# Reordering the opening of a layer-norm, attention and expert-gate kernel, with a new written order of its steps

## The chip, the core and the metric

The kernel runs on one core of a Trainium2 chip. The metric is the device time of one execution in microseconds (us); of several executions the median counts. A profiled execution gives, besides its own time, a trace with the start and the length of every instruction on TensorE (PE; its weight loads are PEld), VectorE (DVE), ScalarE (ACT), GpSimd (POOL) and the DMA queues that SyncE (SP) and ScalarE feed.

## What is computed

For x of shape 4 x 256 x 512 (fp32), 32 heads of 16:

```python
xn = layernorm(x)                                  # no scale, no shift
q, k, v = split(xn @ qkv_w + qkv_b)                # rotary embedding on q and k
s = softmax(causal(q k^T / 4)) v                   # per head, over 256 tokens
s = s @ out_w + out_b
logits = xn @ router_w.T                           # 4 experts, the best 2 kept
delta = sum_e gate_e * (xn A_e^T) B_e^T * 4        # rank 16 each
x = x + s * silu(delta)
```

## The kernel before

The four batches of 256 tokens are worked on one after the other, two tiles of 128 tokens each, and overlap: while the softmax of a batch runs, the projections of the next are already made. All four compute engines and SyncE walk the same list, ORDER, which plan (L77) makes of the text TURNS (L39 to L73); each engine does its own share of each step and waits on semaphores for the others. So the text fixes the order of the instructions in every queue. A word such as `row*2` takes the next two steps of that kind; `proj.b.t.c.j` names batch, tile, column group and quarter.

The steps that matter here:

- `ln_stats`, `ln_apply`: DVE takes mean and variance of a tile (L617, L618), POOL the reciprocal root (L396, L400), DVE makes xn (L622). For tile 1 of batch 0 POOL first waits for the first xn (L399).
- `xt`: PE transposes xn into one of three PSUM banks called misc_bank (L797); ACT copies it to x_hi, rounded to the fp32r format (L482); DVE subtracts to get the rest x_lo (L627) and frees the bank.
- `weights i`: the i-th chunk of weights is loaded by SP into the space of `stack` (L318; 512 KB each for chunks 0 to 3, which are the q and k columns, 580 KB for 4 and 5, the v, expert and router columns; 6 and 7 are the output weights). ACT rounds it to w_hi (L475); the rest w_lo is taken by DVE for chunks 0 to 3 (L613), by POOL for 4 to 7 (L412).
- `proj.b.t.c.j`: x times the weights of column group c (0 is q, 1 is k, 2 and 3 are v, experts and router), in three products: quarters 0 and 1 are x_hi w_hi (L814, two matmuls each), quarters 2 and 3 are x_hi w_lo and x_lo w_hi (L816, L817, four each); q and k end with a bias matmul (L824). In batch 0 each quarter waits for its weight chunk (L809, L811). The first bias matmul also waits for `bias`, which ACT rounds (L468) and DVE splits (L604). For q and k DVE then makes both products of the rotary embedding (L639, L641) and frees the bank, and POOL adds them (L417).
- `qkt`, `mid`: PE transposes q or k (L830); ACT, DVE, ACT and POOL split it into three bf16 parts (L491, L673, L499, L425).
- `stack.b.u`: SP copies the parts of four heads into `stack`, which is the operand of the scores, in five DMAs (L345 four times, L348). The first waits until all parts of the batch are there and, in batch 0, until all raw weights have been read.
- `row`, `rmax`, `seed`: PE makes scores in row layout for the row maxima (L846) in one of two banks, DVE reduces them (L683), and ACT presets the bank for the row after next with the mask (L528). Two of three rows need such a seed.
- `msplit`, `mt`, `tt`, `pv`, `ov`: the maxima are split, transposed and added as operand rows; PE makes the transposed scores (L873), ACT the exponentials (L539), POOL the causal mask (L445), PE the product with v (L897).
- `otok`, `ctxt`, `wo`, `delta`, `gate_a`, `gate_b`, `gmt`: normalisation, output projection, expert path and store.

Ahead of the list PE runs eight rounds of four transposes of the identity (L784, NOPEN); POOL makes all constants (L378 to L389); ACT issues three loads of the bias and one of the rotary table, then loads its function table at its first copy.

Of the kernel before, what the change touches and what calls it, by code (L numbers as in the profile page):

```python
# [43 lines left out]
row*2 rmax*2 seed stack.0.2 proj.1.0.0.3 proj.1.1.0.0 row rmax seed stack.0.3 proj.1.0.2.01 row rmax msplit  # L44
ln_stats proj.1.1.0.12 row*2 rmax*2 proj.1.1.0.3 seed*2 stack.0.4 stack.0.5 proj.1.0.2.2 mt row rmax row rmax
proj.1.0.2.3 seed proj.1.1.2.01 row rmax seed proj.1.1.2.23 row rmax msplit tt proj.1.1.1.0 row rmax tt row rmax
seed proj.1.1.1.12 ln_apply seed mt row rmax tt*2 row rmax seed ln_apply proj.1.1.1.3 xt tt*2 row rmax row gmt
rmax tt seed stack.0.7 qkt*2 msplit tt mid tt proj.1.1.3.0 stack.0.6 proj.1.1.3.123 row*2 mid rmax*2 qkt*2 seed
tt seed mid*2 pv mt row rmax xt tt*2 row rmax seed proj.2.0.0.0 stack.1.0 stack.1.1 proj.2.0.0.123 proj.2.1.1.01
tt*2 row*2 ov rmax*2 msplit seed proj.2.1.1.2 ln_stats tt*2 ln_stats pv mt row rmax row seed ln_apply tt*2  # L50
proj.2.1.0.01 stack.1.2 stack.1.3 row rmax*2 seed ov proj.2.1.0.2 tt*2 row rmax seed row pv rmax seed tt*2 row
gate_a rmax msplit row ov rmax seed proj.2.1.1.3 tt row rmax tt proj.2.1.0.3 seed row stack.1.4 mt stack.1.5
proj.2.0.1.012 row rmax row rmax*2 seed proj.2.0.1.3 proj.2.1.2.0 row rmax seed msplit tt*2 row proj.2.1.2.12 tt
row pv stack.1.6 rmax*2 seed*2 mt row rmax row tt rmax seed proj.2.1.2.3 tt row rmax seed otok.0.0.0 tt
otok.0.0.1 ln_apply row rmax msplit tt stack.1.7 qkt row qkt ov tt mid tt rmax seed proj.2.0.2.0123
proj.2.0.3.0123 row rmax mid qkt*2 seed mid xt pv mid ov row rmax row rmax mt tt*2 stack.2.0 otok.0.1.0
otok.0.1.1 proj.2.1.3.01 seed proj.2.1.3.23 ctxt.0.0.0 row tt*2 rmax seed row rmax delta xt ctxt.0.0.1 pv msplit
tt*2 row rmax seed row mt proj.3.1.0.012 tt stack.2.1 row rmax tt wo.0.0.01 seed gate_b tt stack.2.2 row rmax
# [918 lines left out]
```

## Time and profile before

| | us |
|---|---|
| median of three runs | 227.78 (227.36 to 228.62) |
| the profiled execution's own time | 226.71 |
| its span, first to last instruction | 225.0 |
| PE busy | 208.8 (93%) |
| DVE, ACT, POOL busy | 162.5, 141.1, 127.2 |

The profiled execution spent 1.7 us outside its span and was 1.07 us faster than the median. In the rows further down, a row of the timeline gives start and length in us, engine, line, operation, what is written from what, shapes and a count; in brackets stands the idle time of the engine ahead of it and what ended it. Neighbouring instructions of one kind are merged.

### The profile page before, as it was taken

The page shows a single profiled execution, that of the slowest core. Times are in us where ns is not written, and L with a number is a line of the kernel's source. Part 1 is how long each engine was busy: PE and PEld are TensorE (multiplying, and loading weights), DVE is VectorE, ACT ScalarE, POOL GpSimd, SP SyncE. Part 2 cuts the span into 40 slices and gives each one's busy share as a digit, 9 for nine tenths or more (in the row PEclk, how much of TensorE's full clock was granted, in tenths as well). Part 3 has the DMA queues.
Part 4 walks back from the last instruction along what each step waited for, and adds up shares of the span by engine and source line. Part 5 has one row for each costly group of instructions (what it writes and reads, how often), then busy time and mean ns, then how long its engine had stood idle before and what let it go on. Part 6 is the DMA issues. An engine that isn't in the chain of part 4 may idle for free.

```text
span 225.0 us, 5580 instructions
## 1 busy us (share of the span) xinstructions
PE 208.8 (93%) x1920; PEld 168.7 (75%) x1920; DVE 162.5 (72%) x363; ACT 141.1 (63%) x279; POOL 127.2 (57%) x240
## 2 busy tenths in 40 slices
PE   7449999899999999899999999999999999999993
PEld 7437879778887766788996777787977788776672
DVE  6565565889895687887778978668898678683552
ACT  1680037254587769657987754798879676867620
POOL 7178267186457775655855373587753434666311
PEclk9956999999999999999999999999999999999999
DMA  6999000698980088886027888700687875110102
GB/s 200 374 363 311 10 0 0 94 118 112 115 121 13 5 114 121 109 128 102 3 32 113 112 128 136 99 8 3 90 149 112 145 102 77 47 51 2 51 0 93
DMA packets 14921, 22.30 MB, mean 99 GB/s; under 512 B 4258, under 2 KB 4514, under 8 KB 14894
## 3 DMA queue, kind: packets, MB, share of 16 engines
q1 hardware_dynamic: 13638, 21.56, 52.9%
q10 hardware_dynamic: 1256, 0.39, 0.7%
q8 instruction: 16, 0.26, 0.4%
q14 instruction: 11, 0.09, 0.1%
HBM read 7.01 MB, written 2.10 MB: 40 GB/s over the span
## 4 chain that ended last, share of the span: by engine, by line
PE 36%; SPq 27%; DMA 12%; ACT 10%; issue 5%; POOL 4%; DVE 3%; DVEq 0%; ACTq 0%
SPq L345 22%; DMA stack<-parts 5%; PE misc_bank L814 5%; DMA stack<-in_w_all 4%; POOL parts L425 4%; SPq L348 4%; PE o_bank L897 4%; PE t_bank L873 4%; PE misc_bank L816 4%; PE misc_bank L817 4%; PE row_bank L846 3%; DMA stack<-m_rows 3%; PE misc_bank L773 3%; ACT parts L491 3%; PE misc_bank L775 3%
## 5 line engine op out<-in xcount | busy, mean ns | idle before, releaser
L683 DVE TENSOR_REDUCE mx<-row_bank 128x4 f32<-128x512 f32 x96 | 63.1, 685 | 10.3 <-PE row_bank L846 10.2
L445 POOL TENSOR_SCALAR_AFFINE_SELECT probs<-probs 128x256 f32<-128x256 f32 (+1 forms) x96 | 45.6, 489 | 33.3 <-ACT probs L539 31.9
L539 ACT ACTIVATE probs<-t_bank 128x512 f32<-128x512 f32 x96 | 53.9, 600 | 13.8 <-PE t_bank L873 11.6
L528 ACT ACTIVATE row_bank<-row_seed 128x512 f32<-128x512 bf16 x64 | 38.4, 608 | 17.9 <-DVE mx L683 17.6
L816 PE MATMUL misc_bank<-w_lo,x_hi 128*128 128x512 f32 (+2 forms) x128 | 44.2, 356 | 0.0
L817 PE MATMUL misc_bank<-w_hi,x_lo 128*128 128x512 f32 (+2 forms) x128 | 42.7, 344 | 0.0
L846 PE MATMUL row_bank<-stack 96*128 96x128 bf16 x384 | 33.5, 220 | 2.3 <-DMA stack<-parts 1.8
L814 PE MATMUL misc_bank<-w_hi,x_hi 128*128 128x512 f32 (+2 forms) x128 | 32.5, 380 | 3.1 <-ACT x_hi L482 2.6
L873 PE MATMUL t_bank<-stack 99*128 99x256 bf16 (+1 forms) x256 | 31.9, 246 | 1.0 <-DMA stack<-m_rows 1.0
L417 POOL TENSOR_TENSOR qk_rot<-qk_rot,rope_sin_part 128x512 f32<-128x512 f32 x16 | 20.5, 1284 | 20.9 <-DVE rope_sin_part L641 20.9
L846 PEld LDWEIGHTS row_bank<-stack 96*128 96x128 bf16 x384 | 24.4, 98 | 8.7 <-issue 4.4
L814 PEld LDWEIGHTS misc_bank<-w_hi,x_hi 128*128 128x128 f32 x128 | 22.1, 202 | 6.2 <-ACT x_hi L482 3.0
L817 PEld LDWEIGHTS misc_bank<-w_hi,x_lo 128*128 128x128 f32 x128 | 24.1, 188 | 2.3
L816 PEld LDWEIGHTS misc_bank<-w_lo,x_hi 128*128 128x128 f32 x128 | 24.1, 188 | 2.4
L873 PEld LDWEIGHTS t_bank<-stack 99*128 99x128 bf16 x256 | 18.7, 97 | 7.9 <-issue 4.5
L897 PE MATMUL o_bank<-probs,v_ones 128*17 128x128 f32 (+1 forms) x512 | 23.9, 327 | 0.0
L425 POOL TENSOR_TENSOR parts<-part_rest,parts 128x512 bf16<-128x512 f32 x16 | 18.4, 1165 | 4.0 <-ACT parts L499 3.8
L897 PEld LDWEIGHTS o_bank<-probs,v_ones 128*17 128x17 f32 x512 | 13.2, 97 | 9.0 <-issue 1.3
L491 ACT ACTIVATE parts<-misc_bank 128x512 bf16<-128x512 f32 x16 | 8.9, 609 | 15.7 <-PE misc_bank L830 14.2
L454 POOL TENSOR_TENSOR fin<-fin,xs 128x512 f32<-128x512 f32 x7 | 9.0, 1286 | 13.6 <-DVE fin L757 13.6
L639 DVE TENSOR_TENSOR qk_rot<-misc_bank,rope_t 128x512 f32<-128x512 f32 x16 | 11.0, 690 | 7.7 <-PE misc_bank L824 7.4
L673 DVE TENSOR_TENSOR part_rest<-misc_bank,parts 128x512 f32<-128x512 f32 x16 | 10.6, 687 | 2.5 <-ACT parts L491 2.0
(110 smaller groups left out, 331.9 us busy)
## 6 DMA issues: line engine op xcount, KB each, us to landing
stack<-parts SPq DMA_DIRECT2D x64, 96.0 KB, 3.1
...
out<-fin SPq DMA_DIRECT2D x7, 256.0 KB, 2.7
...
probs<-in_w_out SPq DMA_DIRECT2D x2, 512.0 KB, 11.5
xs<-in_x SPq DMA_DIRECT2D x2, 256.0 KB, 2.6
```

What stands on the lines that cost most here:

```text
L345: sp.dma_start(stack[p0:p0 + D * terms, w, heads, :].rearrange("p h s -> p (h s)"), rows[:, part:part + terms, :, :].rearrange("p a h s -> ...
L425: pool.tensor_tensor(part_of(w, 2, t), rest, part_of(w, 1, t), ALU.subtract).then_inc(parts_ready, 1)
L445: pool.affine_select(out=own, in_=own, compare_op=ALU.is_ge, fill=0.0, base=0, pattern=[[0, heads], [1, P]], channel_multiplier=-1).then_i ...
L528: nc.scalar.activation(row_bank[n % 2][:, :], row_seed[:, :], ACT.Copy).then_inc(row_seeded, 1)
L539: nc.scalar.activation(probs[:, n % NPR, :], t_bank[n % 2][:, :], ACT.Exp, scale=SCALE).then_inc(exp_done, 1)
L683: dve.tensor_reduce(m[:, o:o + 4, (2, 0, 1)[i]], row_bank[n_ % 2][:, :].rearrange("p (h n) -> p h n", h=4), AX.X, ALU.max).then_inc(row_ma ...
L814: pe.matmul(bank, x_hi[:, t, k, :], w_hi[:, k, c0:c1], start=(k == 0), stop=False)
L816: pe.matmul(bank, x_hi[:, t, k, :], w_lo[:, k, c0:c1], start=False, stop=False)
L817: last = pe.matmul(bank, x_lo[:, t, k, :], w_hi[:, k, c0:c1], start=False, stop=(k == KC - 1 and c >= 2))
L846: last = pe.matmul(row_bank[n % 2][:, h * P:(h + 1) * P], stack[0:96, 0, 4 * u + h, t * P:(t + 1) * P], stack[0:96, 1, 4 * u + h, kb * P:( ...
L873: last = pe.matmul(bank[:, j, :], stack[0:99, 1, 4 * u + h, kb * P:(kb + 1) * P], stack[0:99, 0, 4 * u + h, q0:S], start=(j == 0), stop=Tr ...
L897: last = pe.matmul(o_bank[32 * h:32 * h + D + 1, j * S + kb * P:(j + 1) * S], v_ones[:, b % 2, kb, 8 * h + 2 * g + j, :], probs[:, n % NPR ...
```

## The change

1. TURNS is written anew. Both texts hold the same 727 steps. The new one puts both `ln_apply` and both `xt` of batch 0 ahead of all weight chunks but the first, starts the projections between the chunks, and moves steps by some us of work through the whole list.
2. NOPEN goes from 8 to 5: 20 transposes of the identity instead of 32.
3. DVE, not ACT, makes x_hi of the first tile; the new semaphore xh_first says so to PE and DVE.
4. POOL makes pick_rows, ident_b and row_seed behind the `ln_stats` of tile 1 of batch 0, not ahead of the list.
5. SP waits for chunk 0 to land before it issues chunk 2, and for chunk 1 before chunk 3.
6. ACT does a copy of one column at its very start, before it issues its loads.

```diff
 TURNS = """
-ln_stats*2 weights*2 ln_apply*2 weights*4 xt ln_stats xt proj.0.1.0.0 ln_stats proj.0.0.1.0 ln_apply*2
-proj.0.1.0.1 bias proj.0.0.1.1 proj.0.0.0.01 proj.0.0.1.2 bias proj.0.1.0.23 proj.0.0.0.23 proj.0.0.1.3
-proj.0.1.1.012 seed proj.0.1.1.3 qkt*2 mid*2 proj.0.1.3.0123 qkt proj.0.0.3.01 experts qkt mid proj.0.0.3.23 mid
-proj.0.0.2.0123 xt ln_stats proj.0.1.2.0 stack.0.0 stack.0.1 proj.0.1.2.123 xt gate_a gate_b proj.1.0.1.01
-proj.1.0.3.012 proj.1.0.0.01 proj.1.0.3.3 row rmax weights row weights rmax proj.1.0.1.23 seed*2 proj.1.0.0.2
...
+ln_stats*2 ln_apply*2 weights xt*2 proj.0.1.0.0 weights*2 bias*2 weights*2 proj.0.1.0.1 proj.0.0.0.01
+proj.0.1.1.0 proj.0.1.0.23 proj.0.0.0.23 weights proj.0.0.1.01 proj.0.1.1.1 proj.0.0.1.23 proj.0.0.3.0
+proj.0.1.1.23 proj.0.0.3.1 ln_stats proj.0.0.3.23 qkt*2 mid*2 ln_apply qkt*2 proj.0.1.3.01 mid proj.0.1.3.23
+proj.0.0.2.0123 mid xt proj.0.1.2.0 ln_stats*2 proj.0.1.2.123 seed gate_a proj.1.0.1.01 proj.1.0.0.0 stack.0.0
+weights*2 ln_apply proj.1.0.1.2 proj.1.0.3.0 stack.0.1 proj.1.0.0.1 proj.1.0.1.3 row*2 stack.0.2 rmax seed
...
-    NOPEN = 8
+    NOPEN = 5
...
+        def wait_x_hi(eng, step):
+            if nth[step]:
+                eng.wait_ge(xh_ready, nth[step])
+            else:
+                eng.wait_ge(xh_first, 1)
...
+                if i in (2, 3):
+                    sp.wait_ge(w_in[i - 2], 16)
                 sp.dma_start(raw, source[:, k:k + 2, :]).then_inc(w_in[i], 16)
...
             masked(ident, 1.0, ALU.is_equal, -1, 1).then_inc(ident_ready, 1)
-            link(pool.memset(pick_rows[:, :, :].bitcast(F32), 0.0))
-            ...
-            masked(ident_b, 1.0, ALU.is_equal, -1, 1).then_inc(masks_ready, 1)
-            link(pool.memset(row_seed[:, :], 0.0))
...
                     if (b, t) == (0, 1):
+                        link(pool.memset(pick_rows[:, :, :].bitcast(F32), 0.0))
+                        ...
+                        masked(ident_b, 1.0, ALU.is_equal, -1, 1).then_inc(masks_ready, 1)
+                        link(pool.memset(row_seed[:, :], 0.0))
                         ...
...
+            act.wait_ge(act_primed, 1)
+            nc.scalar.activation(rsum[:, 1, 0:1], rsum[:, 0, 0:1], ACT.Copy)
             act.wait_ge(bias_zeroed, 1)
...
-                if kind == "xt":
+                if kind == "xt" and nth[step]:                      # ScalarE
...
+            dve.memset(rsum[:, 0, 0:1], 0.0).then_inc(act_primed, 1)
             dve.memset(bias_raw, 0.0).then_inc(bias_zeroed, 1)
...
                 if kind == "xt":                                    # VectorE
-                    dve.wait_ge(xh_ready, nth[step] + 1)
+                    if nth[step] == 0:
+                        wait_misc_full(dve, step)
+                        dve.tensor_copy(x_hi[:, t, :, :], misc(step)[:, :].rearrange("p (k n) -> p k n", k=KC)
+                                        ).then_inc(xh_first, 1)
+                    wait_x_hi(dve, step)
```

## Rows read from the trace of the kernel before

**Rows 1.** The page: busy time, share of the span and instructions of each engine.
```profile
PE 208.8 (93%) x1920; PEld 168.7 (75%) x1920; DVE 162.5 (72%) x363; ACT 141.1 (63%) x279; POOL 127.2 (57%) x240
```

**Rows 2.** Busy time by stretch; the first line names the columns.
```profile
core 0: us, PE busy (x) PEld busy (x) DVE busy (x) ACT busy (x) POOL busy (x), PEclk, DMA share, GB/s
0.00:16.45 16.45, 8.87 (x40) 7.86 (x41) 9.85 (x18) 8.88 (x10) 8.85 (x26) 0.84 0.90 309
16.45:21.50 5.05, 5.05 (x12) 4.00 (x13) 2.89 (x7) 0.96 (x2) 4.88 (x6) 0.52 1.06 343
39.30:66.40 27.10, 25.98 (x199) 21.46 (x198) 24.02 (x58) 13.62 (x26) 14.19 (x22) 1.00 0.84 112
```

**Rows 3.** What PE waited for from 21.5 us on: us, times, longest.
```profile
PE row_bank L846 <- DMA stack<-parts: 1.8, 3, 0.8
...
PE row_bank L846 <- ACT row_bank L528: 0.4, 1, 0.4
```

**Rows 4.** Timeline of PE.
```profile
1.57 6.66 PE L784 MATMUL row_bank<-ident 128*128 128x128 f32 x32 [1.57 <-POOL ident L375]
11.49 2.34 PE L797 MATMUL misc_bank<-ident,xn 128*128 128x128 f32 x8 [3.26 <-DVE xn L622]
16.45 5.25 PE L814 MATMUL misc_bank<-w_hi,x_hi 128*128 128x512 f32 x12 [2.62 <-ACT x_hi L482]
21.55 0.39 PE L816 MATMUL misc_bank<-w_lo,x_hi 128*128 128x512 f32 x1
24.33 0.40 PE L824 MATMUL misc_bank<-bias_rows,pick_rows 128*128 128x512 f32 x1
30.81 1.04 PE L830 MATMUL misc_bank<-ident,qk_rot 128*128 128x128 f32 x8
45.05 0.62 PE L846 MATMUL row_bank<-stack 96*128 96x128 bf16 x8 [0.74 <-DMA stack<-parts]
```

**Rows 5.** Timeline of ACT, with its copies of weights and x.
```profile
7.23 1.06 ACT L475 ACTIVATE w_hi<-stack 128x1024 fp32r<-128x1024 f32 x1 [1.05 <-DMA stack<-in_w_all]
8.57 1.06 ACT L475 ACTIVATE w_hi<-stack 128x1024 fp32r<-128x1024 f32 x1 [0.28 <-DMA stack<-in_w_all]
14.25 1.17 ACT L475 ACTIVATE w_hi<-stack 128x1160 fp32r<-128x1160 f32 x1 [0.30 <-DMA stack<-in_w_all]
15.33 1.07 ACT L482 ACTIVATE x_hi<-misc_bank 128x512 fp32r<-128x512 f32 x2
```

**Rows 6.** Timeline of DVE.
```profile
4.95 0.18 DVE L618 BATCH_NORM_AGGREGATE ln_mv<-ln_st 128x2 f32<-128x6 f32 x1
12.57 2.36 DVE L613 TENSOR_TENSOR w_lo<-stack,w_hi 128x1024 fp32r<-128x1024 f32 x2
15.94 0.69 DVE L627 TENSOR_TENSOR x_lo<-misc_bank,x_hi 128x512 fp32r<-128x512 f32 x1 [1.01 <-ACT x_hi L482]
```

**Rows 7.** Timeline of POOL.
```profile
5.28 0.23 POOL L396 TENSOR_SCALAR ln_ve<-ln_mv 128x1 f32<-128x1 f32 x1
5.59 0.57 POOL L400 TENSOR_TENSOR ln_rs<-ln_ve,neg_half 128x1 f32<-128x1 f32 x1
```

**Rows 8.** POOL's L412: duration ns min/median/max, first and last start us.
```profile
L412 POOL TENSOR_TENSOR w_lo<-stack,w_hi x2: 2724/3088/3451, 14.0 to 17.4; 128x1160 fp32r<-128x1160 f32 x2
```

**Rows 9.** SP's queue: issues in the timeline, then issue to landing by tile.
```profile
1.70 3.67 SPq L318 DMA_DIRECT2D stack<-in_w_all  x6
39.28 2.58 SPq L345 DMA_DIRECT2D stack<-parts  x4
...
xs<-in_x SPq DMA_DIRECT2D x2, 256.0 KB, 2.6
```

**Rows 10.** The page's groups of DVE's row maxima and ACT's seeds.
```profile
L683 DVE TENSOR_REDUCE mx<-row_bank 128x4 f32<-128x512 f32 x96 | 63.1, 685 | 10.3 <-PE row_bank L846 10.2
L528 ACT ACTIVATE row_bank<-row_seed 128x512 f32<-128x512 bf16 x64 | 38.4, 608 | 17.9 <-DVE mx L683 17.6
```

More of the change, by code:

```diff
@@ L44 @@
[L44 to L58, printed above, removed]
@@ L59 @@
-gate_a row stack.2.5 stack.2.3 tt rmax*2 seed*2 proj.3.1.0.3 wo.0.0.23 row*2 rmax msplit rmax ctxt.0.1.1 tt*2
-proj.3.0.1.01 proj.3.0.0.01 row seed rmax seed ov row rmax proj.3.0.1.23 row mt row rmax*2 seed*2 proj.3.0.0.23
-ctxt.0.1.0 tt row pv rmax msplit ov tt*2 stack.2.4 row*2 rmax proj.3.1.1.012 rmax seed*2 row rmax stack.2.6 tt
-mt row rmax proj.3.1.1.3 seed tt*2 row rmax seed stack.2.7 pv tt*2 row rmax msplit qkt*2 tt*2 row*2 mid*2
-proj.3.0.2.0123 rmax ov tt rmax qkt*2 seed*2 pv mid*2 stack.3.0 tt otok.1.0.0 row*2 mt rmax*2 tt delta wo.0.1.0
@@ new lines @@
+proj.1.1.2.01 seed*2 row rmax msplit proj.1.1.2.23 row*2 proj.1.1.1.0 rmax*2 seed*2 proj.1.1.1.1 ln_apply
+proj.1.1.1.2 mt row ln_stats proj.1.1.0.0 rmax row*2 rmax*2 seed*2 proj.1.1.1.3 proj.1.1.0.1 row rmax msplit row
+rmax tt ln_apply tt proj.1.1.0.2 tt*2 row stack.0.6 rmax proj.1.1.0.3 seed row seed mt tt rmax row rmax tt seed
+proj.1.0.2.012 row rmax seed proj.1.0.2.3 xt tt*2 row rmax stack.0.7 msplit experts qkt*2 tt proj.1.1.3.0 row
+proj.1.1.3.123 mid*2 row rmax xt qkt*2 seed mid*2 pv rmax seed tt*2 row ln_stats*2 mt proj.2.1.0.01 ov
@@ new lines @@
+proj.2.1.0.2 proj.2.0.0.0 rmax row rmax tt proj.2.1.0.3 proj.2.1.1.01 row seed row rmax*2 msplit stack.1.0
+gate_b tt seed tt pv ov tt*2 stack.1.1 row rmax row mt proj.2.0.0.12 proj.2.1.1.2 seed stack.1.2 rmax seed
+gate_a row rmax tt ln_apply proj.2.0.0.3 row*2 rmax*2 tt*2 seed*2 proj.2.1.1.3 proj.2.0.1.01 tt*2 row*2 rmax
+msplit rmax pv seed tt row tt rmax seed row rmax proj.2.0.1.2 mt tt stack.1.3 row rmax row rmax seed
+proj.2.0.1.3 ov proj.2.1.2.012 seed row rmax tt*2 stack.1.4 row pv row rmax seed msplit rmax tt seed row rmax tt
@@ new lines @@
+proj.2.1.2.3 mt stack.1.5 otok.0.0.0 row*2 ln_apply rmax*2 tt*2 otok.0.0.1 gmt proj.2.0.3.01 seed*2
+proj.2.0.3.23 ov row rmax stack.1.7 qkt*2 mid proj.2.1.3.0123 mid tt*2 stack.1.6 row*2 rmax*2 qkt*2 proj.2.0.2.0
+seed*2 msplit mid*2 stack.2.0 proj.2.0.2.123 otok.0.1.0 row tt row tt rmax*2 xt*2 seed pv mt tt ov gate_b row
+rmax tt stack.2.1 row rmax msplit otok.0.1.1 ctxt.0.0.1 proj.3.1.0.012 tt*2 seed proj.3.1.0.3 tt mt tt stack.2.2
+row rmax pv seed ctxt.0.0.0 tt*2 stack.2.4 ov row*2 rmax*2 delta wo.0.0.012 stack.2.3 seed row rmax tt row rmax
@@ new lines @@
+seed*2 pv stack.2.5 row rmax row tt*2 rmax seed wo.0.0.3 ctxt.0.1.0 ctxt.0.1.1 tt*2 row*2 rmax*2 seed
+proj.3.0.1.012 proj.3.0.0.01 msplit row tt stack.2.7 stack.2.6 mt rmax seed gate_a row rmax seed proj.3.0.0.2
+proj.3.0.1.3 proj.3.0.0.3 ov tt*2 row rmax msplit row rmax proj.3.1.1.0 seed proj.3.1.1.123 row rmax row rmax
+tt*2 qkt*2 otok.1.0.0 pv seed mid row*2 rmax mid mt qkt*2 seed mid tt proj.3.0.2.0123 tt row rmax*2 msplit seed
+delta wo.0.1.0 mid tt*2 gmt row rmax row rmax seed*2 stack.3.0 wo.0.1.1 ov wo.0.1.23 ctxt.1.0.0 tt*2 row rmax
@@ new lines @@
+row rmax proj.3.1.3.012 gate_b seed proj.3.1.3.3 row rmax mt pv tt row rmax seed tt otok.1.1.0 otok.1.1.1
+stack.3.1 otok.1.0.1 row ov tt*2 rmax row rmax delta stack.3.2 seed*2 proj.3.0.3.0 msplit proj.3.0.3.123 tt
+stack.3.3 row rmax tt row rmax ctxt.1.0.1 delta seed mt row pv row rmax seed rmax msplit ov tt*2 stack.3.4 gmt
+row*2 rmax seed rmax seed stack.3.5 wo.1.0.01 tt row wo.1.0.2 rmax row tt rmax seed row rmax seed wo.1.0.3
+ctxt.1.1.1 ctxt.1.1.0 tt row*2 mt rmax*2 msplit tt pv tt row otok.2.0.0 ov tt stack.3.6 seed rmax seed mt
@@ new lines @@
+wo.1.1.01 stack.3.7 gate_a tt*2 row rmax row rmax seed wo.1.1.23 ctxt.2.0.0 row tt*2 row rmax seed pv tt*2 row
+rmax row rmax*2 msplit proj.3.1.2.0123 ov seed otok.2.1.0 seed tt*2 row rmax otok.2.0.1 ctxt.2.0.1 tt row rmax
+tt mt seed pv tt*2 gate_b otok.2.1.1 ov row*2 rmax*2 delta*2 tt*2 msplit wo.2.0.0123 mt tt ctxt.2.1.0 tt pv ov
+tt ctxt.2.1.1 tt wo.2.1.01 tt*2 wo.2.1.23 tt*2 gmt pv tt*2 ov otok.3.0.0 delta*2 otok.3.0.1 pv ov ctxt.3.0.0
+otok.3.1.0 ctxt.3.1.0 otok.3.1.1 ctxt.3.0.1 wo.3.0.01 ctxt.3.1.1 wo.3.0.23 wo.3.1.0123
```

28 lines of the change are left out of this document (10 added, 18 removed).

## The prediction, made before the changed kernel ran

> **What bounds the kernel now.** The busy shares come first [rows 1]: TensorE is at 93%, no other engine above 75%. A mean over stages can hide a slow opening, so the same times by stretch come next [rows 2]. Two things are to be seen there. Up to 16.45 us TensorE did 8.87 us of work, and none of it was a projection: 32 opening transposes that keep it awake and 8 transposes of xn [rows 4]. In the next 5.05 us it did twelve matmuls at a mean granted clock of 0.52, that is, at 1.2 GHz. From then on it is dense: 25.98 of 27.10 us in the stretch in which SyncE issues the first batch's stack [rows 2]. The view of waits agrees: after 21.5 us TensorE's longest account is 1.8 us for `stack` [rows 3]. So from 16.45 us to the last output projection the end is set by how early TensorE gets through its fixed list, and a microsecond won in the opening is won at the end unless a later wait eats it.
>
> To compare openings I use one figure, the dense start: the time at which TensorE would have had to begin the projections at full clock, without a wait, to be where it was. One 512-column matmul costs (24.33 - 21.55) / 12 = 0.232 us at 2.4 GHz and 5.25 / 12 = 0.437 us at the low clock [rows 4]. Twelve were done by 21.55, so the dense start of before is 21.55 - 12 x 0.232 = 18.8 us.
>
> **Why it began so late.** The chain runs backwards from 16.45. TensorE waited 2.62 us for x_hi; ScalarE rounded x at 15.33, right behind the sixth weight chunk at 14.25 [rows 4, 5], because the list has all six chunks ahead of `xt`. The chunks came from 7.23 us on, some 1.4 us apart, as fast as the transfers landed. x itself had been ready long before: VectorE had the second tile's mean at 5.13 us [rows 6].
>
> **The new opening, step by step.** The loads of x don't move. GpSimd needs 0.88 us per tile from mean to root (5.28 to 6.16) [rows 7]; its 3.8 us of constants no longer stand ahead of that. Tile 0: mean at about 4.4, root at 5.3, xn (0.55 us) once VectorE is through with tile 1's mean, at 5.9. Tile 1: GpSimd's second root waits for the first xn, so it takes 5.9 to 6.6; xn is there at 7.2. TensorE has done its 20 transposes by 1.57 + 20 x 0.208 = 5.7 [rows 4]. The first xt takes it from 6.0 to 7.0, the second to about 8.3 (1.0 us for four). ScalarE rounds tile 1 until 8.9 (0.54 us) [rows 5]; the first projection quarter uses tile 1 and starts at 9.0.
>
> Weights: chunk 0 landed at 7.2 and chunk 1 at 8.5 [rows 5]. With chunks 2 to 5 held back they should land no later, perhaps 1 us earlier; both are hidden, since ScalarE is busy with chunk 0 until at most 8.3 and with tile 1 until 8.9. Chunk 1 is rounded by 10.0, chunk 2 by 11.1, the bias by 11.7, chunk 3 by 12.7, chunk 4 by 14.1, each 1.06 us (0.63 for the bias, 1.17 for chunk 4). VectorE then has: w_lo 0 (1.22, until 8.8), x_hi of tile 0 (a PSUM copy of this size doesn't occur on VectorE; the subtraction beside it takes 0.69 [rows 6], bounds 0.5 to 0.7, I take 0.65), two x_lo of 0.65, w_lo 1, w_lo 2, the bias split 0.65, w_lo 3: x_lo of tile 1 at 10.9, w_lo 1 at 12.1, bias at 14.0, w_lo 3 at 15.2.
>
> TensorE: two matmuls at 9.0, then from 10.05 without a gap, 0.437 us each at the low clock. The order asks for tile 0's x_hi at 10.9 (there at 9.5), chunk 2 at 12.7, x_lo at 13.5, the bias behind 15 (14.0). Everything is there in time as long as the clock is low. When does it rise? It was 4.85 us behind the start of dense work before (16.45 to about 21.3) [rows 2, 4], so I take 14.9. By then 2 + 4.85 / 0.437 = 13.1 matmuls are done, the dense start is 14.9 - 13.1 x 0.232 = 11.9: **6.9 us earlier**. Bounds: the opening transposes stayed at 0.208 us each, against (1.04 - 0.28) / 7 = 0.109 later, for nearly all of 6.66 us [rows 4]; a rise 6.7 us after 10.05 gives 12.5, 6.3 us earlier. If the clock never falls, the bias and the bank of the first projection limit, and it comes to 8.3 us.
>
> **Down to the first scores.** GpSimd takes chunk 4's w_lo from 14.1 (3.05, the mean) [rows 8], two rotary sums of 1.3, then chunk 5's until 24.0, just when TensorE wants it. That leaves the last `qkt` at 27.9 against 35.7, with four `mid` on GpSimd behind it: parts at 32.5 against 39.28, when SyncE began its stack [rows 9]. The first scores came 5.8 us after that [rows 4, 9], so now at 38.3: **6.8 us earlier**, which agrees with the dense start. Ahead of these scores the new list has 25.0 us of TensorE work, the old one 24.8: three more quarters of proj.1.0.1 and one less of other kinds, 0.3 us to the good. SyncE's issues (3.2 us for the four heads of a `stack` step: 39.28 to 42.5), counted against TensorE's work up to the row that wants them, leave the same margins in all batches, within 2 us, in both lists.
>
> **The rest of the list.** Both hold the same 727 steps. One cover differs: a seeded row must wait for its bank's maximum and seed, 0.69 + 0.61 us [rows 10] and some 0.6 for the row's own end and the hand-offs, 1.9 in all (1.2 without a seed). The old list falls short of that in TensorE work between a row and the next but one at 5 places, by 0.7 us together; the new one at 12, by 2.1. That costs up to 1.4, most of it while SyncE's issues are the slower side anyway: I take 1.1, bounds 0 to 2. Masks to `pv`, maxima to `mt`, `mt` to `tt` keep at least 1.8, 2.8 and 3.0 us. The closing steps are nearly the same: no change.
>
> **At nothing:** the early table load (ScalarE idled 1.05 us ahead of chunk 0 [rows 5]; without that cover 1.3 us); the moved constants, first needed by the bias matmul after 15 us and done by 11.5; the store of v_bias, second x and output weights, which all stand behind the paced chunks in SyncE's queue and are asked for after 25 us. The pacing itself: x took 2.6 us for 256 KB from issue to landing [rows 9], at 350 GB/s another 256 KB is 0.7, so chunk 2, issued between 6.5 and 7.2, lands between 9.8 and 10.6, before ScalarE wants it at 10.0, or 0.6 after. Chunks 3 to 5 follow at most 0.9 late. Bounds 0 to 0.9, taken as 0.2.
>
> **The sum.** -6.8 for the first scores, -0.3 for less work left, +1.1, +0.2, rounded: -6.0 on the profiled execution's 226.71, that is 220.7. The median of before lies 1.07 above that execution, so 227.78 - 6.0 = 221.8.
>
> **Rivals.**
> 1. VectorE and GpSimd in each other's way. GpSimd's w_lo of chunk 4 took 3.45 us, chunk 5's 2.72 [rows 8]: the first started at 14.03, while VectorE's own w_lo ran until 14.93 [rows 6], and was 0.73 longer. The Trainium skill (SBUF — State Buffer, "Who interferes with whom") says that a VectorE operation with two SBUF inputs and a GpSimd operation that reads SBUF exclude each other, and that the one that starts first keeps the port; by that rule, the trace agrees here. In the new opening VectorE's w_lo 3 and GpSimd's w_lo 4 both want to start at 14.0 to 14.1. If GpSimd is first, VectorE's stands until 16.8 and ends at 18.0, the first rotary products end at 19.4 and not 17.5, and the bank for proj.0.0.1, wanted at 18.2, comes 1.2 late; the rotary sums and chunk 5 go the same way, about 2 us at the first scores. Then 223.8. For it: the two times. Against: VectorE's predecessor is only 0.1 late in my count. Chance 0.2.
> 2. The front gain is not kept: first scores come early, but SyncE's 26 us of issues for batch 0 now meet less projection work at the right places, and half is given back as waits for `stack`: 227.78 - 3 = 224.8. Against: the equal margins. Chance 0.1.
> 3. The opening doesn't do what it says: something else in the in-order queues holds tile 1 until the later chunks, say the paced chunks land 3 us late each. Then TensorE starts densely at 16, and the time stays within 1 us of 227.8. Chance 0.07.
> 4. Slower: the hand-off of seeded rows. If the tighter rows cost TensorE 0.15 us more at each of the 64 seeds [rows 10], that is 9.6 us against 6.9 won: 230.5. It decides from 0.11 us per seed on. For it: 17.9 us of ScalarE's idle time ends with a row maximum [rows 10]. Against: TensorE lost only 0.4 us to seeds before [rows 3]. Chance 0.07.
> 5. The clock stays up from the opening transposes, and the opening gives 8.3: 220.0 at best, 219 with a hand-off that costs nothing. Chance 0.1.
>
> **Numbers.** My forecast has 0.46. The range goes from 218.8 (a gain of 9) to 226.0 (rival 2 with part of rival 1). A measurement can tell about 0.5%, 1.1 us, from no change. Faster by more: forecast, 1, 2 and 5, 0.86; within: 0.07; slower: 0.07.
>
> **What the changed profile should show.** The first L814 near 9.0 us and no gap above 0.5 us behind 10.1; granted clock at 1.0 from about 15; the second `xt` ending near 8.3; chunk 2 rounded by 11.1 to 11.7; SyncE's first stack issue near 32.5 and the first row near 38.3; TensorE's waits after 21.5 us below 6.5 us in sum (4.5 before, of which [rows 3] show the largest; with 10 or more the forecast is wrong). The forecast is wrong if the first stack issue comes after 35, or if it comes at 32 and the end doesn't follow.

## The result and the profile after

The changed kernel takes 222.07 us (220.34 to 223.0), the kernel before 227.58 beside it: a ratio of 0.9752, with a 95% interval of 0.9711 to 0.9793. The profiled execution of the changed kernel is a long one of its kind: 223.0 us with a span of 221.2. The same kernel was run once more (called "changed again" below), and its profiled execution took 220.74 us with a span of 219.0. Both traces are used, because what differs between them is instructive.

The page of the changed kernel: the span, the busy times and the granted clock in 40 slices of 5.53 us.

```profile
span 221.2 us, 5558 instructions
...
PE 208.0 (94%) x1908; PEld 165.5 (75%) x1908; DVE 163.3 (74%) x365; ACT 140.0 (63%) x279; POOL 126.5 (57%) x240
...
PEclk9859999999999999999999999999999999999999
```

The busy times of the engines are those of [rows 1] within 1.1 us (the weight loads, PEld, have 3.2 us less, with twelve transposes fewer), so next to no work has gone; 3.8 us of span have. The clock line (9 is 90% or more of full speed) departs from full in the opening alone: half in the third slice, full again behind it. The timeline tells what stands there. PE first, then ACT, DVE, POOL and SP's queue, changed kernel:

```profile
1.57 4.53 PE L804 MATMUL row_bank<-ident 128*128 128x128 f32 x20 [1.57 <-POOL ident L387]
9.75 5.08 PE L834 MATMUL misc_bank<-w_hi,x_hi 128*128 128x512 f32 x10 [1.64 <-ACT x_hi L496]
...
16.33 0.40 PE L836 MATMUL misc_bank<-w_lo,x_hi 128*128 128x512 f32 x1
...
26.95 1.86 PE L850 MATMUL misc_bank<-ident,qk_rot 128*128 128x128 f32 x12
29.02 0.66 PE L850 MATMUL misc_bank<-ident,qk_rot 128*128 128x128 f32 x4 [0.21 <-DVE part_rest L693]
...
41.12 0.62 PE L866 MATMUL row_bank<-stack 96*128 96x128 bf16 x8 [1.14 <-DMA stack<-parts]
...
8.15 1.06 ACT L489 ACTIVATE w_hi<-stack 128x1024 fp32r<-128x1024 f32 x1 [5.86 <-DMA stack<-in_w_all]
9.11 0.58 ACT L496 ACTIVATE x_hi<-misc_bank 128x512 fp32r<-128x512 f32 x1
12.15 1.06 ACT L489 ACTIVATE w_hi<-stack 128x1024 fp32r<-128x1024 f32 x1 [1.52 <-DMA stack<-in_w_all]
15.03 1.06 ACT L489 ACTIVATE w_hi<-stack 128x1024 fp32r<-128x1024 f32 x1 [1.30 <-DMA stack<-in_w_all]
...
10.44 0.68 DVE L644 CAST x_hi<-misc_bank 128x512 fp32r<-128x512 f32 x1
16.11 1.23 DVE L628 TENSOR_TENSOR w_lo<-stack,w_hi 128x1024 fp32r<-128x1024 f32 x1 [0.81 <-ACT w_hi L489]
31.14 0.69 DVE L693 TENSOR_TENSOR part_rest<-misc_bank,parts 128x512 f32<-128x512 f32 x1 [1.12 <-POOL parts L437]
32.25 0.69 DVE L693 TENSOR_TENSOR part_rest<-misc_bank,parts 128x512 f32<-128x512 f32 x1 [0.42 <-POOL parts L437]
...
17.76 2.73 POOL L424 TENSOR_TENSOR w_lo<-stack,w_hi 128x1160 fp32r<-128x1160 f32 x1 [5.98 <-ACT w_hi L489]
32.57 2.30 POOL L437 TENSOR_TENSOR parts<-part_rest,parts 128x512 bf16<-128x512 f32 x2 [0.42 <-ACT parts L513]
...
34.89 2.58 SPq L357 DMA_DIRECT2D stack<-parts  x4
```

The projections begin at 9.75 us and not at 16.45, ten of them at half speed: 5.08 us. The first row of scores comes at 41.12 against 45.05 [rows 4], and the span ends 3.8 us earlier. What was won at the first row, 3.9, is what is won at the end. Behind it TensorE waits about as little as before: 5.0 us in sum from 18 us on. These are the two longest of its waits there, and the one for a row maximum (us, times, longest):

```profile
PE row_bank L866 <- DMA stack<-parts: 1.6, 3, 1.1
PE t_bank L893 <- DMA stack<-m_rows: 1.0, 2, 0.6
...
PE row_bank L866 <- DVE mx L703: 0.3, 1, 0.3
```

"Changed again", the same lines of its timeline:

```profile
8.70 4.31 PE L834 MATMUL misc_bank<-w_hi,x_hi 128*128 128x512 f32 x10 [0.69 <-ACT x_hi L496]
12.84 0.40 PE L836 MATMUL misc_bank<-w_lo,x_hi 128*128 128x512 f32 x1
...
38.55 0.62 PE L866 MATMUL row_bank<-stack 96*128 96x128 bf16 x8 [1.11 <-DMA stack<-parts]
...
6.33 1.06 ACT L489 ACTIVATE w_hi<-stack 128x1024 fp32r<-128x1024 f32 x1 [4.04 <-DMA stack<-in_w_all]
```

Here chunk 0 landed at 6.33 and not 8.15, the projections began 1.05 us earlier, and the first row came 2.6 us earlier. By the dense start of the prediction: in the first trace some 14 matmuls were done by 16.33, so 16.33 - 14 x 0.232 = 13.1; in the second 10 by 12.84, so 12.84 - 10 x 0.232 = 10.5. The forecast was 11.9, between them. From the first row to the end it is 221.2 - 41.1 = 180.1 us in the one and 219.0 - 38.55 = 180.4 in the other, 225.0 - 45.05 = 179.9 before. So in these three traces the gain and its spread are made ahead of the first row, and the rest moves as one block.

Two readings go with the 2.6 us. The first is where the clock comes back; windows of the changed kernel (columns as in [rows 2]; the third column from the end is the granted clock, the last is GB/s):

```profile
7.50:8.00 0.50, 0.50 (x4) 0.37 (x4) 0.00 (x0) 0.00 (x0) 0.39 (x3) 1.00 0.32 100
8.00:8.50 0.50, 0.11 (x2) 0.00 (x0) 0.00 (x0) 0.35 (x1) 0.39 (x3) 1.00 0.16 57
9.50:10.00 0.50, 0.25 (x1) 0.26 (x2) 0.50 (x1) 0.50 (x2) 0.42 (x1) 0.50 0.38 102
16.00:16.50 0.50, 0.50 (x3) 0.40 (x2) 0.39 (x1) 0.08 (x1) 0.00 (x0) 0.68 1.06 285
```

and of "changed again":

```profile
12.00:13.00 1.00, 1.00 (x5) 0.82 (x4) 1.00 (x2) 0.00 (x0) 0.00 (x0) 0.80 0.99 365
```

In the first trace the granted clock is at 1.00, 2.4 GHz, until shortly before the projections begin (1.00 still at 8.5), at 0.50, 1.2 GHz, when they start, and back at about 16.3; in the second it is back between 12 and 13. The second reading is the last column: while chunk 0 was still not there, with two chunks in flight, the transfers had run down to 100 GB/s, and to 57 in the half microsecond in which it landed. Why chunk 0 came at 8.15 in one execution and at 6.33 in the other, no row shows. The holding back of the later chunks isn't needed for such a spread: in the kernels further down that leave it out, ScalarE took chunk 0 between 5.87 and 7.97.

### The profile page after: what moved, and what is told of

It is laid out like the page before. It is cut to its first block, busy times and chain, and to the rows that moved or that the text cites. A ratio compares the mean times of both kernels' runs of the same rounds, so it can differ in the third digit from the quotient of the medians.

```text
span 221.2 us, 5558 instructions
## 1 busy us (share of the span) xinstructions
PE 208.0 (94%) x1908; PEld 165.5 (75%) x1908; DVE 163.3 (74%) x365; ACT 140.0 (63%) x279; POOL 126.5 (57%) x240
## 4 chain that ended last, share of the span: by engine, by line
PE 35%; SPq 32%; DMA 10%; ACT 8%; POOL 5%; issue 4%; DVE 3%; ACTq 0%; DVEq 0%
SPq L357 26%; DMA stack<-parts 6%; SPq L360 5%; POOL parts L437 5%; PE misc_bank L834 4%; PE misc_bank L836 4%; PE misc_bank L837 4%; PE o_bank L917 4%; PE t_bank L893 4%; DMA stack<-in_w_all 3%; PE row_bank L866 3%; ACT parts L513 3%; ACT parts L505 2%; PE misc_bank L793 2%; PE misc_bank L795 2%
## 5 line engine op out<-in xcount | busy, mean ns | idle before, releaser
L542 ACT ACTIVATE row_bank<-row_seed 128x512 f32<-128x512 bf16 x64 | 38.2, 607 | 12.7 <-DVE mx L703 11.5
L837 PE MATMUL misc_bank<-w_hi,x_lo 128*128 128x512 f32 (+2 forms) x128 | 43.2, 348 | 0.0
L866 PE MATMUL row_bank<-stack 96*128 96x128 bf16 x384 | 34.0, 219 | 2.2 <-DMA stack<-parts 1.6
L834 PE MATMUL misc_bank<-w_hi,x_hi 128*128 128x512 f32 (+2 forms) x128 | 33.1, 379 | 2.6 <-ACT x_hi L496 2.2
L893 PE MATMUL t_bank<-stack 99*128 99x256 bf16 (+1 forms) x256 | 32.2, 247 | 1.0 <-DMA stack<-m_rows 1.0
L834 PEld LDWEIGHTS misc_bank<-w_hi,x_hi 128*128 128x128 f32 x128 | 21.9, 199 | 7.3 <-ACT x_hi L496 1.9
L693 DVE TENSOR_TENSOR part_rest<-misc_bank,parts 128x512 f32<-128x512 f32 x16 | 10.5, 685 | 4.6 <-ACT parts L505 2.9
L489 ACT ACTIVATE w_hi<-stack 128x1024 fp32r<-128x1024 f32 (+1 forms) x6 | 6.6, 1095 | 9.4 <-DMA stack<-in_w_all 9.4
```

Source lines behind the costliest of these rows:

```text
L542: nc.scalar.activation(row_bank[n % 2][:, :], row_seed[:, :], ACT.Copy).then_inc(row_seeded, 1)
L834: pe.matmul(bank, x_hi[:, t, k, :], w_hi[:, k, c0:c1], start=(k == 0), stop=False)
L837: last = pe.matmul(bank, x_lo[:, t, k, :], w_hi[:, k, c0:c1], start=False, stop=(k == KC - 1 and c >= 2))
L866: last = pe.matmul(row_bank[n % 2][:, h * P:(h + 1) * P], stack[0:96, 0, 4 * u + h, t * P:(t + 1) * P], stack[0:96, 1, 4 * u + h, kb * P:( ...
L893: last = pe.matmul(bank[:, j, :], stack[0:99, 1, 4 * u + h, kb * P:(kb + 1) * P], stack[0:99, 0, 4 * u + h, q0:S], start=(j == 0), stop=Tr ...
```

## The experiments

Times are medians; the ratio is against the kernel before on the same chip, with its 95% interval.

**Which part makes the gain.** Four kernels: one part undone, or one alone. The changed kernel without the pacing:

```diff
-                if i in (2, 3):
-                    sp.wait_ge(w_in[i - 2], 16)
```

> The changed kernel without SyncE's two waits (part 5 undone); all else as changed. Theory: holding chunks 2 to 5 back cost the opening its supply. In the changed kernel chunk 0 landed at 8.1 us, chunks 2 to 5 at 12.1, 15.0, 16.5 and 18.0, against 7.2, 9.9, 11.2, 12.8 and 14.2 before, and GpSimd ran from 17.8 to 28.2 us without a gap on w_lo and rotary sums, so the parts came at 34.9. Without the waits the landings should fall back to those of before, GpSimd should start near 14.1, the first stack issue should come 1.5 to 2.5 us earlier, and the time should be 219.5 to 221. Rival: the waits give chunks 0 and 1 the transfer engines for themselves; without them chunk 1 comes later and the start of the projections moves by a microsecond: 222 to 223.5.

Measured: 222.99 us, 0.981 [0.9765, 0.9855], a miss. In its trace chunk 3 was back at 11.81 and the first row at 38.99, 2.1 us ahead of the first trace of the changed kernel, but the median is no lower. The kernel before with nothing but the new list:

```diff
 TURNS = """
-ln_stats*2 weights*2 ln_apply*2 weights*4 xt ...
+ln_stats*2 ln_apply*2 weights xt*2 proj.0.1.0.0 ...
```

> The kernel before with the new list alone (32 opening transposes, constants first on GpSimd, ScalarE rounds both tiles, no paced chunks). Theory: the order is what brings the gain, since it alone takes x out from behind six weight chunks. Constants first cost 0.7 us on the way to x, 32 transposes hold TensorE until 8.2, so the second transpose of x ends near 10.2, ScalarE rounds it at 10.8 and chunk 1 at 11.9; TensorE is dense from 12, 2 us later than in the changed kernel, but chunks 2 to 5 come 2 to 4 us earlier. Expected 222 to 224. Rival: the order doesn't work without the other parts; the opening gains less than half and the time is 225 to 227.

Measured: 221.16 us, 0.9749 [0.9707, 0.9791]. The changed kernel with the old list (the same hunk reversed):

> The changed kernel with the old list: parts 2 to 6 without part 1. Theory: x_hi of tile 1 still stands behind six chunks on ScalarE, and these land up to 3.8 us later because of the pacing: sixth chunk at 18.0, first projection matmul near 19 to 20 against 16.45, and the time 229 to 231, slower than before. Rival: the small parts bring a gain of their own (x ready earlier, constants out of the way): 224 to 226.

Measured: 229.52 us, 1.0127 [1.0079, 1.0174]. And the new list with the pacing alone added to the kernel before:

> The kernel before with the new list and the two waits of SyncE, nothing else. Theory: in the two profiles the waits moved chunks 2 to 5 back by 2 to 3 us and the first row maximum by 2.1 us, so this should be 1 to 2 us slower than the list alone (221.2): 222 to 223. Rival: the medians (222.1 with the waits, 223.0 without) are right that the waits help or do nothing: 220.5 to 221.5.

Measured: 221.46 us, 0.972 [0.9669, 0.977]: the 1 to 2 us that the pacing was expected to cost are not there.

The list alone gives the whole gain: 0.9749 beside 0.9752. The other five parts on the old list make the kernel 1.3% slower, and its first projections show where a part of that begins:

```profile
17.28 5.33 PE L833 MATMUL misc_bank<-w_hi,x_hi 128*128 128x512 f32 x12 [4.21 <-ACT x_hi L495]
```

In the old list all six chunks stand ahead of `xt`, so the late paced chunks hold x_hi: 17.28 against 16.45 [rows 4]. (Its first row is 1.2 us late, and 0.7 us more is lost behind that, which no run explains.) In the new list only chunk 0 stands there, and the same lateness costs nothing that the medians can tell (221.46 beside 221.16, intervals on top of each other). GpSimd's constants, the fewer transposes, VectorE's x_hi and the early table load are absent from the list-only kernel, and it is no slower. Which of the list's many moves makes the gain no run separates, since the list was changed as a whole; that it is the x chain is read from the traces, where the first projection starts 6.6 to 7.8 us earlier and the changed kernel takes as long behind the first row as the kernel before.

The list-only kernel keeps all 32 opening transposes, and its granted clock did not fall:

```profile
8.00:16.00 8.00, 7.04 (x36) 5.41 (x34) 7.45 (x10) 7.31 (x9) 2.03 (x3) 1.00 1.05 378
```

The same stretch of the kernel with the pacing added has 1.00 too. So the low clock of the changed kernel comes in with its smaller parts; the run with added transposes below points to part 2, the fewer transposes, though no run undoes that part by itself.

The trace of the list-only kernel holds a surprise at its end. Its first row came at 38.42, as in "changed again", but its span is 220.8 and not 219.0: of the 6.6 us won at the first row 2.4 are given back behind it. PE and ACT, from its timeline, and PE's waits from 199 us on:

```profile
38.42 0.62 PE L847 MATMUL row_bank<-stack 96*128 96x128 bf16 x8 [1.12 <-DMA stack<-parts]
...
207.00 0.60 ACT L575 ACTIVATE fin<-misc_bank 128x512 f32<-128x512 f32 x1 [1.53 <-DMA out<-fin]
...
PE misc_bank L907 <- DVE fin L751: 1.2, 1, 1.2
```

TensorE waited 1.2 us for VectorE's `fin`, that for ScalarE's tanh, and that for the store of the output tile two before, whose buffer it uses. It is taken up below.

**The run of the changed kernel again,** with no edit, for the spread between executions.

> The changed kernel itself once more, on the same chip as the others of this call. Theory: 222.1 as before, with a spread of some 2.5 us whose cause lies ahead of the first scores: when the clock rises (mean granted clock 0.983 to 0.996 over its runs) and when the chunks land. A profile near 220.5 should then show the first row maximum some 2 us earlier than the 41.6 of the first profile and the same distance from there to the end (179.7 us). Rival: the spread comes from the body, and the distance from the first row maximum to the end varies as much as the time.

Measured: 222.14 us (220.25 to 223.03), 0.9752 [0.9695, 0.9809]; its profile is the second one above.

**Does the clock cost what the dense start says?** Twelve transposes of the identity more, four behind the first `xt` and eight behind the second, so that TensorE isn't idle ahead of the projections:

```diff
+            open_rows(NOPEN)
...
+                    if nth[step] == 0:                  # behind xt
+                        open_rows(1)
+                    if nth[step] == 1:
+                        open_rows(2).then_inc(row_opened, 1)
```

> The changed kernel with twelve more transposes of the identity: four behind the first transpose of x and eight behind the second, where TensorE stood idle from 6.5 to 7.4 and from 8.1 to 9.75 us. Theory: the granted clock fell to 0.5 at 9.5 us because TensorE had been idle, and rose only at 16.3; with the holes filled it stays at 1.0 or comes back by 11 to 13 us. The matmuls of the opening then wait for chunks, so the gain is smaller than the 3 us that the low clock cost: 220.5 to 221.5, and the spread between runs (220.3 to 223.0) shrinks. Rival: the opening waits for chunks 2 to 5 and GpSimd in any case and the clock changes nothing: 222.

Measured: 221.88 us, 0.9742 [0.9688, 0.9796]. A window, and six matmuls in it:

```profile
10.00:12.00 2.00, 1.36 (x6) 0.83 (x6) 1.97 (x4) 0.91 (x2) 1.80 (x6) 1.00 0.87 244
...
11.38 1.89 PE L841 MATMUL misc_bank<-w_hi,x_hi 128*128 128x512 f32 x6 [0.31 <-DVE x_lo L647]
```

The clock stays at 1.00, and the median doesn't move by more than its interval: 1.36 us of work in 2.00, where at the low clock there was no gap. TensorE at full speed waits for its operands instead. Rival 5 of the prediction, the clock staying up, is what this kernel does, and it doesn't bring the 2 us. Something smaller may be there: from ScalarE's start on chunk 0 (7.68) to the first row (39.44) it took 31.8 us, against 33.0 and 32.2 in the two traces of the changed kernel; the medians can't tell this from nothing.

The same without the pacing, so that the chunks are there:

```diff
-                if i in (2, 3):
-                    sp.wait_ge(w_in[i - 2], 16)
```

> The changed kernel with the twelve extra transposes and without SyncE's two waits. Theory: with the clock up (0.999 in the run with the extra transposes alone) TensorE's opening is bound by the chunks, and without the waits these come 1 to 3 us earlier; the first row maximum should start near 38.5 us against 39.9 (extra transposes alone), 39.4 (no waits alone) and 41.6 (changed kernel), and the time should be 220 to 220.8. Rival: the order alone already gave 221.2, and what is won ahead of 39 us is lost behind it: 221 to 222.

Measured: two groups, 221.52, 222.3 and 222.91 us, and 225.95, 226.23 and 226.45; the ratio, 0.9759, counts the lower group alone. The expected 220 to 220.8 was missed, and the two groups are what the next experiments are about. The profiled execution, 222.3, belongs to the lower one; DVE and POOL where chunks 3 and 4 are split:

```profile
14.47 1.22 DVE L625 TENSOR_TENSOR w_lo<-stack,w_hi 128x1024 fp32r<-128x1024 f32 x1
...
14.55 3.72 POOL L421 TENSOR_TENSOR w_lo<-stack,w_hi 128x1160 fp32r<-128x1160 f32 x1 [2.60 <-ACT w_hi L486]
```

This is rival 1 of the prediction, all but a tie: VectorE began 0.08 us before GpSimd, and GpSimd's subtraction took 3.72 us, where it takes 2.73 alone. The changed kernel without the pacing shows the same near-tie in its trace: 14.49 and 14.52, GpSimd's 3.79 long.

**Who comes first on the two engines.** The kernel above with chunk 5's split given to VectorE as well:

```diff
-                if kind == "weights" and step[2] >= 4:                # GpSimd
+                if kind == "weights" and step[2] in (4, 6, 7):
...
-                if kind == "weights" and step[2] < 4:                 # VectorE
+                if kind == "weights" and step[2] in (0, 1, 2, 3, 5):
```

> The same kernel as e5 with the w_lo of chunk 5 on VectorE instead of GpSimd. Theory: GpSimd is the last to release the parts; in the changed kernel it ran from 17.8 to 28.2 us without a gap, 2.7 us of it on chunk 5 between the rotary sums. Moved to VectorE (1.2 to 1.4 us, where it stood idle for 2.2 us ahead of the third rotary product), the third rotary sum needn't wait; first stack issue 1 to 1.5 us earlier than in e5, time 219 to 219.8. Rival: TensorE is dense there and sets the last qkt itself: no change against e5.

Measured: 223.93 us (220.34 to 226.68), a miss. The profiled execution was the longest, 226.68:

```profile
14.76 3.74 DVE L625 TENSOR_TENSOR w_lo<-stack,w_hi 128x1024 fp32r<-128x1024 f32 x1
43.33 1.29 DVE L700 TENSOR_REDUCE mx<-row_bank 128x4 f32<-128x512 f32 x2 [0.18 <-PE row_bank L870]
...
14.69 2.74 POOL L421 TENSOR_TENSOR w_lo<-stack,w_hi 128x1160 fp32r<-128x1160 f32 x1 [2.44 <-ACT w_hi L486]
```

Now GpSimd was first, by 0.07 us. It took its 2.74, and VectorE's took 3.74 and not 1.22: it ends when GpSimd's has ended and 1.07 more. The first row maximum came at 43.33; in the kernel of the two groups it came at 39.00. Next, the same kernel of two groups with the tie taken out, VectorE first:

```diff
+                    if i == 4:
+                        pool.wait_ge(w_lo_done[3], 1)
```

> The kernel of e5 (twelve extra transposes, SyncE's waits taken out) with one wait more: GpSimd starts chunk 4's w_lo only when VectorE's w_lo of chunk 3 is done. Theory: e5 fell into two groups, 221.5 to 222.9 and 225.9 to 226.5, because these two operations became ready within 0.1 us of each other (14.47 and 14.55) and the one that started second stood until the first was through; where GpSimd was first (seen in the profile of e6: 14.69 against 14.76) VectorE's took 3.74 us, not 1.22, and the first row maximum came 4.3 us later. With the wait VectorE is always first: all runs 220.5 to 223, none near 226. Rival: the two groups come from something else on the chip, and runs near 226 occur here too.

Measured: 221.19 us (220.24 to 222.49), 0.9725 [0.9683, 0.9767]; no run near 226. Its trace:

```profile
13.46 1.22 DVE L627 TENSOR_TENSOR w_lo<-stack,w_hi 128x1024 fp32r<-128x1024 f32 x1
...
14.82 2.72 POOL L423 TENSOR_TENSOR w_lo<-stack,w_hi 128x1160 fp32r<-128x1160 f32 x1 [3.33 <-DVE w_lo L627]
```

And the other way about, GpSimd first by force: GpSimd signals right ahead of its split, and VectorE waits for that ahead of its own.

```diff
+                    if i == 4:
+                        pool.memset(turn[:, :], 0.0).then_inc(turn_taken, 1)
...
+                    if i == 3:
+                        dve.wait_ge(turn_taken, 1)
```

> e5 with the opposite wait: VectorE starts chunk 3's w_lo only after GpSimd has done one small memset right ahead of its w_lo of chunk 4, so that GpSimd is always first. Theory: VectorE's operation then takes 3.7 us instead of 1.2 in every run, and all runs are 225 to 227, as the slow group of e5. Rival: the order of the two doesn't matter, and the runs are spread as in e5 or near 222.

Measured: 224.59 us (223.21 to 225.93), 0.9885 [0.9834, 0.9936], a little below the 225 to 227 expected.

```profile
14.02 3.65 DVE L630 TENSOR_TENSOR w_lo<-stack,w_hi 128x1024 fp32r<-128x1024 f32 x1 [0.60 <-POOL turn L423]
...
13.87 2.71 POOL L424 TENSOR_TENSOR w_lo<-stack,w_hi 128x1160 fp32r<-128x1160 f32 x1
```

The pair shows the price: the order of two instructions, kept up by a wait in either kernel and by one small memset in the second, makes 224.59 out of 221.19, and the intervals lie apart (0.9683 to 0.9767, 0.9834 to 0.9936). That the upper group of the two-group kernel is this collision is argued from it and not shown: no run of that group was profiled, and its slowest runs lie 1.9 us above the median of the forced kernel; the upper group also had a mean clock of 0.991 to 0.992 against 0.996 to 1.0.

**The wait at the end.** The kernel with VectorE first, and three output buffers instead of two:

```diff
-                act.wait_ge(stored[f % 2], 16 * (f // 2))
+                act.wait_ge(stored[f % 3], 16 * (f // 3))
```

> e9 with three buffers for the output tile instead of two. Theory: in the new list the last tile's tanh on ScalarE waits for the store of the tile two before it, issued only some 3 us earlier; that store landed late in e2 and e5, TensorE waited 1.2 and 1.5 us for the bank, and 1.3 us were lost between the sixth store and the end. With a third buffer there is nothing to wait for: 0 to 1.3 us faster than e9, 0.6 on average, and the distance from the first row maximum to the end 179.5 to 180.3. Rival: the wait was an accident of those two profiles; no difference.

Measured: 221.62 us, 0.975 [0.9707, 0.9793], beside 221.19 without it: a miss. TensorE's waits in its trace, the longest from 20 us on and the longest in the last 22 us:

```profile
PE t_bank L899 <- DMA stack<-m_rows: 2.5, 4, 1.1
...
PE misc_bank L932 <- ACT o_t L563: 0.4, 1, 0.4
```

No wait for VectorE's `fin` is left, but the trace of the kernel without the edit has none either: it stood in three other traces (1.2 us in the list-only kernel, 1.0 with the pacing added, 1.5 in the kernel of two groups) and in neither of the changed kernel. So at most some executions pay it, and whether the third buffer saves them these runs can't tell. On this kernel, chunk 5's split on VectorE once more, now without the tie:

> e10 with chunk 5's w_lo on VectorE. Theory: with the collision excluded the shorter GpSimd queue shows; GpSimd is the last to release the parts, first stack issue up to 1.3 us earlier than in e10, time 219 to 220.5, the best of all. Rival: TensorE, dense from 11 us, sets the last qkt: the same as e10 within 0.3 us.

Measured: 221.04 us (219.74 to 222.47), 0.9722 [0.9678, 0.9767].

```profile
17.53 2.54 DVE L627 TENSOR_TENSOR w_lo<-stack,w_hi 128x1160 fp32r<-128x1160 f32 x1
...
31.43 2.57 SPq L354 DMA_DIRECT2D stack<-parts  x4
```

GpSimd had one subtraction of 2.7 us less, and the expected 219 to 220.5 was missed. SyncE began its first stack at 31.43; without the edit it was 33.07, but there ScalarE had taken chunk 0 at 7.97 and not 6.41. Counted from that it is 25.0 against 25.1 us: nothing. GpSimd's queue doesn't set that time. None of these versions lies below the changed kernel by more than the intervals (the lowest are 221.04, 221.16 and 221.19).

**What the spread hangs on.** The six traces of kernels with added transposes and no pacing, side by side (us): when ScalarE starts on chunk 0, the first row, and the difference; then the span from the first row on.

| kernel | chunk 0 | first row | difference | behind it |
|---|---|---|---|---|
| transposes added, no pacing | 7.44 | 38.56 | 31.1 | 181.9 |
| the same, chunk 5 on VectorE, GpSimd first in the trace | 7.74 | 42.89 | 35.2 | 182.0 |
| VectorE first | 6.42 | 37.68 | 31.3 | 180.8 |
| the same, three output buffers | 7.97 | 39.30 | 31.3 | 182.1 |
| the same, chunk 5 on VectorE | 6.41 | 37.62 | 31.2 | 180.4 |
| GpSimd first | 5.87 | 40.49 | 34.6 | 181.5 |

The rows for the third and the fourth line:

```profile
6.42 1.06 ACT L488 ACTIVATE w_hi<-stack 128x1024 fp32r<-128x1024 f32 x1 [4.13 <-DMA stack<-in_w_all]
37.68 0.62 PE L872 MATMUL row_bank<-stack 96*128 96x128 bf16 x8 [1.09 <-DMA stack<-parts]
...
7.97 1.06 ACT L488 ACTIVATE w_hi<-stack 128x1024 fp32r<-128x1024 f32 x1 [5.68 <-DMA stack<-in_w_all]
39.30 0.62 PE L872 MATMUL row_bank<-stack 96*128 96x128 bf16 x8 [1.13 <-DMA stack<-parts]
```

Where VectorE was first, the first row stands 31.1 to 31.3 us behind the landing of chunk 0, whatever the edit: the spread ahead of the first row is that landing. Where GpSimd was first it is 3.4 and 3.9 us more, the price of the order. In the two traces of the changed kernel 1.8 of the 2.6 us are the landing, and 0.8 goes with the clock. Behind the first row the time is not the same everywhere either, 180.4 to 182.1 here; of that the waits for `fin` are a part, and the rest is open.

## Why the prediction came out right

**The cause.** It put the gain on the order of the list, the x chain ahead of the chunks, and on nothing else. The list-only kernel gives it all, and the traces place it ahead of the first row; the mechanism was right. The sizes of several steps were not, and some of the closeness is luck.

**The x chain.** Forecast: second `xt` done at 8.3, x_hi at 8.9, first projection at 9.0. Measured: 7.45 + 0.66 = 8.1 for the `xt`, and 9.75 and 8.70 for the first projection. The identity transposes ended at 1.57 + 4.53 = 6.1 and not 5.7, but those of xn were cheaper than in my sum (0.66 us for four, not 1.0; the granted clock was 1.00). VectorE's x_hi took 0.68, as reckoned (0.65). In the first trace ScalarE was the late one: chunk 0 landed at 8.15, its copy ended at 9.2, and x_hi stood behind it. I had written that this landing is hidden as long as the copy is done by 8.3; that cover was gone here, and it cost the 0.75 us.

**The clock and the dense start.** Forecast: rise at 14.9, dense start 11.9, bounds 12.5 and 8.3 us. Measured: 16.3 and 13.1, then 12 to 13 and 10.5. So the bound on the late side was too narrow by 0.6 us, and the middle was right only as a middle: I had taken the one delay that the trace of before showed, 4.85 us, as if it were fixed, and the two traces show that it is not. The late bound has two faults of its own. Its sum gives 12.7, not 12.5 (10.05 + 6.7 - 17.3 x 0.232). And it took the slow opening transposes for a sign of the low clock, which the rows don't bear out; the kernel before, and the one with added transposes:

```profile
2.00:8.00 6.00, 6.00 (x32) 5.99 (x30) 2.69 (x10) 2.05 (x2) 3.72 (x13) 1.00 0.98 319
...
7.86 1.04 PE L805 MATMUL row_bank<-ident 128*128 128x128 f32 x8
```

The opening ones ran at a granted clock of 1.00 throughout, and the same transposes at the same clock took 1.04 us for eight behind the second `xt`. What slows those of the opening is open.

**The pacing: mis-sized.** "Chunks 3 to 5 follow at most 0.9 late" does not hold. ScalarE took chunk 3 at 15.03 and 13.12 in the two traces, where it took it at 11.24 before; chunk 2 at 12.15 and 9.99 against 9.96; chunk 5 at 17.98 and 16.09 against 14.25 [rows 5]. Chunks 3 to 5 are 1.8 to 3.8 us later than before. I had reckoned a lone transfer by 350 GB/s; with two in flight the rate fell to 100 and then 57 GB/s (windows above) by the time that SyncE was let past its wait. The term of 0.2 in the sum did no harm all the same: between the first projection and 21 us no wait of TensorE for a chunk shows in either trace, and with the list alone the pacing moved the median by 0.3 us, less than the intervals.

**Down to the first scores: mis-sized by 1.3 us.** From the dense start to the first stack I put 20.6 us (11.9 to 32.5). It was 34.89 - 13.1 = 21.8 and, in "changed again", 32.43 - 10.5 = 21.9. Half of the excess stands ahead of the end of the last `qkt`: 29.68 and 27.19, 16.6 and 16.7 us behind the dense start and not 16.0. The other half is from there to the first stack: 5.2 us in both, not the 4.6 of 27.9 to 32.5. The new list runs the four `qkt` of batch 0 in one go, 26.95 to 29.7. Their `mid` steps go from ScalarE to VectorE, back to ScalarE and to GpSimd through two `part_rest` buffers, so the second pair waits for the first: VectorE idled 1.12 and 0.42 us for GpSimd (31.14 and 32.25), and TensorE 0.21 for the bank of the last `qkt`. I counted GpSimd's work and not that round of hand-offs. That is why a dense start of 10.5, 1.4 better than forecast, still gave the first stack at 32.43, the forecast's time. The first row then came 6.2 and 6.1 us behind the stack, not 5.8. In the first trace the stack, at 34.89, came within 0.1 us of the sign by which the forecast was to be wrong.

**The body.** Forecast: -0.3 for less work, +1.1 for tighter rows, so 0.8 us more behind the first row. Measured: 180.1 and 180.4 against 179.9, that is 0.1 to 0.5. TensorE's waits are 5.0 us in sum from 18 us on; I had asked for less than 6.5. Only 0.3 us of it ends with a row maximum. So the 1.1 for tighter rows was too much in these two traces.

**The sum.** The forecast's terms add up to -5.8, which it rounded to -6.0. With the measured terms: -3.9 at the first row and +0.1 behind it give -3.8 of span, and the profiled execution's own time fell by 3.7, from 226.71 to 223.0; in "changed again" -6.5 + 0.5 = -6.0 gives 220.7, which is its 220.74. So the forecast of 220.7 on that basis was the better of two executions, in which a first row 0.3 us late and a body 0.3 us cheaper than forecast cancel. The medians fell by 227.58 - 222.07 = 5.5 us. The forecast of 221.8 agrees with 222.07 partly by luck: the median of before lies 1.07 above its own profiled execution, the median of the changed kernel between its two.

**The rivals.** 1, the port: it did not happen in the changed kernel, since the late chunk 4 keeps the two apart (VectorE's subtraction ends at 17.3, GpSimd's starts at 17.76). Without the pacing the two met, and the priced size, 2 us at the first scores, was 3.4 with the order forced, counted from chunk 0 (2.8 by the row maximum, 40.93 against 38.11). The Trainium skill (SBUF — State Buffer, "Who interferes with whom") says that the engine that starts first keeps the shared port for its whole instruction; every one of these rows agrees. 2 and 4, the gain not kept and slower seeds: not in the changed kernel, where what the first row wins is there at the end but for 0.1 to 0.5 us; in the trace of the list-only kernel 2.4 us are given back, half of it by the wait for `fin` and not for `stack`. 3: it needed chunks 3 us late each to hold tile 1; chunk 3 was as late as that in the first trace, but tile 1 isn't behind it. 5: the added transposes made it so, and no further gain came that the medians show.
